# Line attention in an eight-layer kernel: q and k rows prepared earlier in the round, coordinates stored component by component, two kinds of copies moved to VectorE

**Trace summary.** The page is one execution under the profiler, slowest core; times in us unless marked ns, Lnnn a source line. Parts: engine busy times, 40 slices in busy tenths (PEclk is TensorE's granted clock), DMA queues, the critical chain, the costliest instruction groups (busy, mean ns, idle before and its releaser), DMA issues.

```text
span 776.3 us, 16640 instructions
## 1 busy us (share of the span) xinstructions
PE 594.7 (77%) x6220; PEld 391.8 (50%) x6220; DVE 513.8 (66%) x1350; ACT 404.8 (52%) x723; POOL 227.6 (29%) x300
## 2 busy tenths in 40 slices
PE   2899954734777878787876857798867899999865
PEld 2677742723334434443432336687745456556554
DVE  7989947573455645455451177899889767666785
ACT  4588849222767657676664764323067322222474
POOL 7345664130110102011000031377735411210253
PEclk9999985666999889898987968899999999999999
DMA  9401230002102011110201000000000000000012
GB/s 322 76 3 30 45 147 30 1 3 59 43 21 61 16 51 29 34 45 20 60 18 49 3 0 1 0 2 0 0 1 0 1 1 0 1 0 0 1 41 69
DMA packets 36494, 24.95 MB, mean 32 GB/s; under 512 B 19778, under 2 KB 34628, under 8 KB 36036
## 3 DMA queue, kind: packets, MB, share of 16 engines
q1 hardware_dynamic: 35772, 23.37, 10.6%
q10 hardware_dynamic: 648, 0.59, 0.3%
HBM read 10.32 MB, written 2.10 MB: 16 GB/s over the span
## 4 chain that ended last, share of the span: by engine, by line
PE 28%; issue 25%; DVE 20%; ACT 11%; DVEq 6%; POOLq 3%; SPq 3%; POOL 1%; DMA 1%; ACTq 0%
ACT z L387 4%; PE ps L1099 3%; PE ps L1094 3%; SPq L431 3%; ACT shared L1165 3%; DVEq L350 2%; DVE shared L1762 2%; POOLq L371 2%; DVE shared L1573 2%; DVE st L349 2%; PE ps L857 2%; PE ps L1085 2%; PE ps L1086 2%; PE ps L673 2%; PE ps L907 2%
## 5 line engine op out<-in xcount | busy, mean ns | idle before, releaser
L1258 ACT ACTIVATE shared<-ps 128x1024 f32<-128x1024 f32 x144 | 145.0, 1025 | 85.6 <-PE ps L836 84.6
L368 POOL TENSOR_TENSOR rstd<-arg,minus_half 128x4 f32<-128x4 f32 (+1 forms) x56 | 62.8, 1122 | 297.5 <-DVE arg L356 210.8
L387 ACT ACTIVATE z<-x_tile,shift,rstd 128x128 f32<-128x128 f32 (+1 forms) x192 | 78.2, 483 | 45.8 <-POOL shift L372 45.7
L857 PE MATMUL ps<-shared 128*32 128x512 f32 (+7 forms) x1024 | 89.2, 462 | 0.1
L829 PE MATMUL ps<-mask_add,ident_b 64*64 64x128 bf16 x576 | 37.2, 248 | 48.7 <-DMA shared<-shared 41.5
L829 PEld LDWEIGHTS ps<-mask_add,ident_b 64*64 64x64 bf16 x576 | 16.8, 106 | 87.6 <-DMA shared<-shared 33.4
L836 PE MATMUL ps<-shared 36*64 36x448 bf16 (+7 forms) x1024 | 60.0, 304 | 0.0
L857 PEld LDWEIGHTS ps<-shared 128*32 128x32 f32 x1024 | 27.6, 119 | 43.2 <-issue 37.4
L349 DVE BATCH_NORM_STATS2 st<-x_tile 128x6 f32<-128x128 f32 (+1 forms) x224 | 48.3, 277 | 0.0
L1595 DVE COPY shared<-ps 128x512 f32<-128x512 f32 x16 | 11.1, 691 | 56.0 <-PE ps L857 56.0
L564 POOL TENSOR_TENSOR shared<-shared 128x128 f32<-128x128 f32 x8 | 3.2, 399 | 152.9 <-ACT shared L1271 152.9
(11 more groups left out here) (191 smaller groups left out, 1422.5 us busy)
## 6 DMA issues: line engine op xcount, KB each, us to landing
shared<-shared SPq DMA_DIRECT2D x180, 48.0 KB
shared<-in_x_blocks SPq DMA_DIRECT2D x4, 512.0 KB, 6.4
x_tile<-in_x SPq DMA_DIRECT2D x1, 2048.0 KB, 11.3
shared<-shared SPq DMA_DIRECT2D x16, 128.0 KB, 2.8
shared<-in_zeros SPq DMA_DIRECT2D x2, 1024.0 KB, 6.0
out_x<-x_tile SPq DMA_DIRECT2D x8, 256.0 KB, 2.3
late<-in_dft_f SPq DMA_DIRECT2D x1, 768.0 KB, 4.5
shared<-shared ACTq DMA_DIRECT2D x12, 48.0 KB
```

Source lines behind the costliest of these rows:

```text
L368: ins = e.tensor_tensor(rstd[q][:, 0:k, :], arg[q][:, 0:k, :], minus_half[:, 0:k * NT].rearrange("p (k i) -> p k i", k=k), ALU.pow)
L387: ins = e.activation(z[q][:, i, :], x_tile[:, tile(seq(stage, b), i)], ACT.Identity, bias=shift[q][:, i:i + 1], scale=rstd[q][:, 0, i:i + 1])
L857: ins = e.matmul(bank(4)[32 * i:32 * i + 32, KB * j:T], v_pair[q][:, j, 4 * g + i, :], pr_, start=(j == 0), stop=(j == 4))
L1258: e.activation(dst, src, ACT.Exp, scale=SCALE).then_inc(s("p_ready"), 1)
```

**Starting point.**

| | before |
|---|---|
| time, median of 3 | 778.32 us (777.36 to 780.29) |
| the profiled execution | 778.39 us, span 776.3 us |
| TensorE matmuls, share of the span | 77% |
| VectorE, ScalarE, GpSimd | 66%, 52%, 29% |
| mean granted TensorE clock | 0.897 |
| one exponential of a unit (L1258), 18 a round | 1.02 us |
| 128x768 subtraction, square, reduction on VectorE (L1559, L1561, L1563) | 0.96, 0.96, 0.95 us |
| coordinate copy on ScalarE (L1231), two a batch | 0.60 us |
| value copy on ScalarE (L1239), two a batch | 0.58 us |

**Reference program.**

```python
def exterior(p1, p2):                      # six components of a line, unit length
    parts = [p1[..., i] * p2[..., j] - p1[..., j] * p2[..., i] for i, j in _PAIRS]
    L = jnp.stack(parts, axis=-1)
    n = jnp.maximum(jnp.linalg.norm(L, axis=-1, keepdims=True), 1e-12)
    return L / n
...
q1 = (x_bigram @ W1_q).reshape(B, T, H, 4)     # x_bigram: token and the token before it
q2 = (x_bigram @ W2_q).reshape(B, T, H, 4)
L_q = exterior(q1, q2)
k1 = (x @ W1_k).reshape(B, T, H, 4)
k2 = (x @ W2_k).reshape(B, T, H, 4)
L_k = exterior(k1, k2)
JL_k = L_k @ _J6.T                             # components reversed, two signs
attn = jnp.einsum('bqhc,bkhc->bhqk', L_q, JL_k) * scale
attn = softmax(where(causal, attn, -inf))
out = jnp.einsum('bhqk,bkhd->bqhd', attn, x @ W_v + b_v)
return out @ W_o + b_o                         # 16 heads of 8
```

**Change tried.** The rows of a batch are scaled one round earlier: the body of round b now scales batch b+2 at its end (`unit_rows(b + 2)`), where before it scaled b+1 in its middle. The transposes of batch b+1 follow units 0 and 1 instead of 6 and 7, its splits come at the beginning of VectorE's round, the projection of b+2 follows units 6 to 9 instead of 11 to 14, and its length guess unit 13 of the round before instead of unit 2. Coordinates, products and lines are stored with the component as the slower index, so the heads of a component lie side by side; the weights are permuted on the host to match, and the reduction over components becomes additions. The tiles `coord`, `m_a`, `m_b`, `line`, `rows_c` keep their sizes. The copies of coordinates and values move from ScalarE to VectorE. For batch 0 the squared lengths are formed within ffn0, and its 24 transfers are divided by halves between the queues of SyncE and ScalarE, before by sides. The normalisation of batch b+3 on ScalarE moves from unit 11 to unit 16.

```diff
@@ -180,11 +181,11 @@
         probs = [part([4, 1024]) for q in range(2)]
         assert feed_forward_end <= cursor[0]
         qkT = [part([PAIRS, 2 * T], BF16) for q in range(2)]
-        coord = part([2, 2 * NT * HEADS, 6])
-        m_a = part([2, NT * HEADS, COMPS])
-        m_b = part([2, NT * HEADS, COMPS])
-        line = part([2, NT * HEADS, COMPS])
-        rows_c = part([2 * NT * 2, COMPS, PAIRS])
+        coord = part([2, GROUPS, HALF_ROWS])
+        m_a = part([GROUPS, HALF_ROWS])
+        m_b = part([GROUPS, HALF_ROWS])
+        line = part([GROUPS, HALF_ROWS])
+        rows_c = part([GROUPS, HALF_ROWS])
         parts = part([2, 3, T], BF16)
         rest = part([T])
         len2 = part([2 * NT * HEADS])
@@ -420,13 +421,13 @@
             if upd[stage] > 0:
                 e.wait_ge(s("x_updated"), B * upd[stage])
 
-        def load_qk(e, b, side):
+        def load_qk(e, b, side, halves=(0, 1)):
 
             for x in range(3):
                 e.wait_ge(s("part_ready"), 6 * b + 3 * side + x + 1)
                 for slot in range(SLOTS):
                     if SLOT_PARTS[side][slot] == x:
-                        for half in range(2):
+                        for half in halves:
                             first = ROWS_B * half + COMPS * slot
                             e.dma_start(qkT[b % 2][first:first + COMPS, :, T * side:T * side + T],
                                         parts[HALF_ROWS * half:HALF_ROWS * (half + 1), side, x, :]).then_inc(s("qk_loaded"), 16)
@@ -480,9 +481,8 @@
             for b in range(B):
                 if b >= 2:
                     e.wait_ge(s("scored"), UNITS * (b - 1))
-                load_qk(e, b, 0)
-                if b >= 1:
-                    load_qk(e, b, 1)
+                for side in range(2):
+                    load_qk(e, b, side, (0, 1) if b > 0 else (0,))
             od = out.rearrange("(n p) c -> p n c", p=P)
             for b in range(B):
                 e.wait_ge(s("x_updated"), B * (len(ln_stages) - 1) + b + 1)
@@ -580,13 +580,13 @@
                     lengths(0, 0)
                     e.wait_ge(s("att_bias"), 1)
                     add_bias(0, 0)
+                    lengths(1, 1)
                     add_bias(1, 1)
 
                     def body(b, q):
-                        if inside(b + 1):
-                            lengths(b + 1, 1 - q)
                         if inside(b + 2):
                             add_bias(b + 2, q)
+                            lengths(b + 2, q)
                         if inside(b + 3):
                             ln_rstd(e, stage, b + 3, 1 - q)
                     pairs(e, body, fixed=True)
@@ -760,8 +760,10 @@
 
             def turn_z5(b, q):
                 e.wait_ge(s("z_ready"), B * upd["attn"] + b + 1)
-                if b > 0:
-                    e.wait_ge(s("coord_copied"), 2 * b)
+                if b == 1:
+                    e.wait_ge(s("coord_copied"), 2)
+                elif b > 1:
+                    e.wait_ge(s("k_split"), b)
                 for i in range(NT):
                     ins = e.transpose(bank(5)[:, P * i:P * i + P], z[q][:, i, :], ident[:, :])
                 ins.then_inc(s("turned"), 1)
@@ -769,8 +771,7 @@
             def project(b, q, half, tiles):
 
                 if tiles[0] == 2 * half:
-                    if half == 0:
-                        e.wait_ge(s("turn_bank_free"), nt + b + 3)
+                    e.wait_ge(s("turn_bank_free"), nt + b + 3)
                     if b > 0:
                         e.wait_ge(s(("q_split", "k_split")[half]), b)
                 rows = bank((7, 5)[half]).rearrange("p (v s i f) -> p v s i f", v=2, s=2, i=2)
@@ -784,7 +785,10 @@
                     ins.then_inc(s("coord_bank"), 1)
 
             def value_rows(b, q):
-                e.wait_ge(s("coord_copied"), 2 * b + 1)
+                if b == B - 1:
+                    e.wait_ge(s("q_split"), B)
+                else:
+                    e.wait_ge(s("coord_copied"), 2 * b + (3 if b > 0 else 1))
                 for j in range(NJ):
                     toks = zT[q][:, 1 + KB * j:1 + KB * j + KB]
                     e.matmul(bank(7)[0:KB, KB * j:KB * j + KB], toks, w_val[:, 0:KB], start=True, stop=True)
@@ -795,13 +799,13 @@
 
                 e.wait_ge(s("rows_ready"), b + 1)
                 if side == 0:
-                    e.wait_ge(s("v_copied"), 2 * b + 2)
+                    e.wait_ge(s("v_copied"), 2 * b if b > 0 else 2)
                 elif inside(b + 1):
-                    e.wait_ge(s("turn_bank_free"), nt + b + 4)
+                    e.wait_ge(s("coord_copied") if b > 0 else s("turn_bank_free"), 2 * b + 2 if b > 0 else nt + 4)
                 for i in range(NT):
                     n = 2 * (NT * side + i)
                     ins = e.transpose(bank((7, 5)[side])[0:2 * HALF_ROWS, P * i:P * i + P],
-                                      rows_c[:, n:n + 2, :, :].rearrange("p n c r -> p (n c r)"), ident[:, :])
+                                      rows_c[:, n:n + 2, :].rearrange("p n f -> p (n f)"), ident[:, :])
                 ins.then_inc(s(("q_turned", "k_turned")[side]), 1)
 
             def scores(b, q, u):
@@ -914,7 +918,7 @@
                             body(b, b % 2)
                             if b == 3:
                                 turn_z5(0, 0)
-                            if b == 5:
+                            if b == 4:
                                 project(0, 0, 0, (0, 1))
                                 project(0, 0, 1, (2, 3))
                 elif stage == "attn":
@@ -923,8 +927,8 @@
 
                     e.matmul(bank(4)[:, 0:C], b_v_wide[:, :], w_o[:, :], start=True, stop=False)
                     e.matmul(bank(4)[:, 0:C], ones_row[:, :], b_o_row[:, :], start=False, stop=True).then_inc(s("bias_bank"), 1)
+                    turn_z5(1, 1)
                     value_rows(0, 0)
-                    turn_z5(1, 1)
                     turn_side(0, 0)
                     turn_side(0, 1)
                     project(1, 1, 0, (0, 1))
@@ -935,53 +939,53 @@
                     def body(b, q):
                         first = b == 0
                         scores(b, q, 0)
+                        if inside(b + 1):
+                            turn_side(b + 1, 0)
                         if not first:
                             weigh(b - 1, 1 - q, 4, 0)
                         scores(b, q, 1)
+                        if inside(b + 1):
+                            turn_side(b + 1, 1)
                         if not first:
                             weigh(b - 1, 1 - q, 4, 1)
                         scores(b, q, 2)
                         if not first:
                             weigh(b - 1, 1 - q, 5)
-                        if inside(b + 1):
-                            value_rows(b + 1, 1 - q)
                         scores(b, q, 3)
+                        scores(b, q, 4)
                         if not first:
                             turn_pv(b - 1, 1)
-                        scores(b, q, 4)
                         if inside(b + 2):
                             turn_z5(b + 2, q)
                         scores(b, q, 5)
                         weigh(b, q, 0, 0)
                         scores(b, q, 6)
-                        if inside(b + 1):
-                            turn_side(b + 1, 0)
+                        if inside(b + 2):
+                            project(b + 2, q, 0, (0,))
                         weigh(b, q, 0, 1)
                         scores(b, q, 7)
-                        if inside(b + 1):
-                            turn_side(b + 1, 1)
+                        if inside(b + 2):
+                            project(b + 2, q, 0, (1,))
                         if not first:
                             turn_att(b - 1)
                         scores(b, q, 8)
+                        if inside(b + 2):
+                            project(b + 2, q, 1, (2,))
                         scores(b, q, 9)
+                        if inside(b + 2):
+                            project(b + 2, q, 1, (3,))
+                        weigh(b, q, 1, 0)
+                        scores(b, q, 10)
                         if not first:
                             out_rows(b - 1)
-                        weigh(b, q, 1, 0)
-                        scores(b, q, 10)
                         weigh(b, q, 1, 1)
                         scores(b, q, 11)
-                        if inside(b + 2):
-                            project(b + 2, q, 0, (0,))
                         scores(b, q, 12)
                         weigh(b, q, 2)
-                        if inside(b + 2):
-                            project(b + 2, q, 0, (1,))
+                        if inside(b + 1):
+                            value_rows(b + 1, 1 - q)
                         scores(b, q, 13)
-                        if inside(b + 2):
-                            project(b + 2, q, 1, (2,))
                         scores(b, q, 14)
```

(171 more changed lines are left out.)

**After the run.** The kernel now needs 3.3% less time.

| | before | changed |
|---|---|---|
| time, median | 778.26 us (777.36 to 780.29) | 752.89 us (750.59 to 754.42) |
| ratio, 95% interval | | 0.9669 (0.9641 to 0.9696) |
| the profiled execution | 778.39 us, span 776.3 us | 750.59 us, span 748.5 us |
| mean granted clock | 0.897 | 0.912 |
| last residual add of the attention stage starts | 457.2 us | 427.2 us |

The change takes 25.4 us off. The forecast was 746 us, within 733 to 760 us.

The account below looks back on a forecast made before the run. The prediction took a closed loop from length guess over scaling and 24 transfers back to the guess, 34.1 us, to bound attention rounds. Sum: 778.3 - 46 + 17 - 3 = 746 us, range 733 to 760 us.

Parts of the forecast that it names:

- 46 us less 17 us given back: At seven attention round boundaries, 7 x (4.5 + 2.1) = 46 us vanish; in-order waits return 7 x 2.4 = 17 us.
- the named wait: Late in a round, ScalarE asks for batch b+2's squared lengths behind unit 13 and waits 2 us for VectorE.
- The other half of the step: The normalisation behind unit 16 waits for GpSimd once more; together with ScalarE's wait, 2.4 us a round.
- roughly even: VectorE's work per round: gains about 2.6 us of copies, loses the strided scaling and the reduction; it isn't full.
- The first scores were to come 3 us sooner: At the attention stage's start, guess and scaling come earlier and the scaling is shorter: perhaps 3 us gained.
- Slower was given 0.03: In-order waits of TensorE or ScalarE outgrow 6.6 us a round and the clock falls; 7.5 us gives about 785 us.

**Why the forecast was right, and which of its steps were not.**

**The main cause: the transfers of q and k no longer end a round.** Attention works in eight rounds, one for each batch, each of 18 units (scores on TensorE, exponential on ScalarE). In the kernel before, the scores of a batch waited for 24 transfers, issued one after another at 0.72 us each, whose rows hung on a guess of the lengths made in the same round: a loop of about 34 us. Between rounds TensorE waited for it seven times, 3.7 to 4.5 us six times and 6.6 us the last, and then worked 4.6 us at half clock (the prediction took 4.2 us). With the rows ready a round ahead, that wait is 0.8 us in six rounds together, and a round that prepares a batch takes 30.4 us instead of 33.8 us. That the transfers made the round long is shown by the kernel before with only half of them for batches 2 to 7: 749.2 us against 777.9 us, 28.7 us less, as much as the change brings (25.4 us), while VectorE and ScalarE kept their order and their load. Making the loop cheaper without opening it brought nothing: with the component-major layout alone its scaling was 0.4 us shorter, and the kernel took 783.6 us against 777.9 us, slower; where these 5.7 us lie is not fully shown.

**The size, 46 us less 17 us given back.** The forecast was 29 us for the rounds; from the first exponential to the last residual add the profiles differ by 31.8 us. The prediction had 6.6 us of a round vanish (a wait of 4.5 us, and 2.1 us lost at half clock) and 2.4 us come back, which makes 29.7 us for a round that prepares a batch; it was 30.4 us, so by this sum about 3.2 us came back. The even sum hides uneven rounds: round 0 became 2.5 us longer, and round 6, with nothing to project, 11.2 us shorter, as it had the wait of 6.6 us.

**The wait that came back was another than the one named.** The prediction had ScalarE wait 2 us a round for the squared lengths: projection done 17 us into a round, 7.5 us more for VectorE, and ScalarE asking at 22.5 us. ScalarE waited 0.3 us. The 7.5 us were right (7.7 us), but the projection was done at 14.2 us and ScalarE asked at 21.5 us. TensorE waited 1.9 us instead, for a copy of a weighed sum out of PSUM that stands behind the squared lengths in VectorE's list, and the clock fell behind that wait: some 3 us at half clock in a round, 1.5 us lost. So the named wait failed, and that the term came near its size (2.4 us expected, about 3.2 us measured) was luck, by a neighbouring mechanism. The other half of the step, that the normalisation behind unit 16 waits for GpSimd, did not happen in these rounds either, but it was close behind: with the copy of the weighed sum moved ahead the kernel stayed at 751.1 us, because the normalisation then waited 1.3 to 1.6 us and the last exponential with it. Only with copy, statistics and rstd (the normalisation's factors) all moved ahead did it fall to 742.7 us, with rounds of 28.2 to 29.4 us, the first of them at a clock of 1.00.

**The copies were taken as no part of the gain, and that was wrong.** The change moves the copies of coordinates and values from ScalarE to VectorE. The prediction wrote "roughly even" for VectorE's work (it became 1.1 us more in a round) and gave the relief of ScalarE no term. With coordinate and value copies back on ScalarE (behind units 8, 10 and 13) the changed kernel took 772.4 us, 19.5 us more. The trace points not to ScalarE's load, which is then 22.8 us of a 33.6 us round, but to the place in its queue (no run tried another place): the second coordinate copy began 2.4 us after the projection had ended, behind two exponentials, while VectorE, idle at that moment, begins it after 0.04 us. The delay travelled down the lines to the copy of the weighed sum, and TensorE's wait for that grew from 1.9 to 4.3 us. The gain of 25 us thus is no sum of parts: the earlier rows make it possible, and prompt copies keep most of it from being given back.

**The first scores were to come 3 us sooner and came 4.2 us later**, counted from the first residual add of ffn0, the layer before the attention (48.9 us before, 53.1 us after). The scaling did become shorter, 1.10 instead of 2.49 us, but guess and scaling did not come earlier (guess at 163.9 against 162.9 us, scaling at 172.0 against 168.0 us). GpSimd has the guess of batch 0 at 164.6 us and takes it up at 169.9 us, because its list puts rstd of batch 2 first, and VectorE's statistics for that stand behind the value copy it now makes. With the lengths put first, the distance from the guess to the first exponential fell from 26.4 to 23.0 us. Behind that, VectorE does the whole preparation of batch 1 before the rounds, and then the copy of the bias, for which TensorE's first scores wait 7.3 us, until 188.2 us. ScalarE begins the guess for batch 1 only at 188.0 us, and its first exponential comes behind that, at 190.3 us. With 3 us expected to be gained and 4.2 us lost this term is 7.2 us off, the largest miss of the sum; the rounds made up 2.8 us of it, and the stages ahead and behind (-2.4 and +2.2 us) cancel. So the profiled spans differ by 27.8 us where 32 us were forecast; the medians, 25.4 us apart, lie 2.4 us below that.

**Slower was given 0.03**, for waits above 6.6 us a round. The kernel with its copies back on ScalarE shows how near a harmless-looking order comes to that: rounds of 32.4 to 33.6 us, with 5.5 us of the 25 us left.

The Trainium skill, "TensorE: Matmul & The Clock Gate", section "HAM oscillation — how this bites in real kernels", describes matmul bursts that each start at the low clock because a wait for a DMA comes before each. The traces agree: in the kernel before the clock is 0.50 at the start of each round, behind the wait for transfers, and with copy, statistics and rstd moved ahead it is 1.00 throughout a round of 28.2 us that has no such wait. But a wait for a DMA is not needed: in the changed kernel the clock fell behind waits of 1.9 us for a copy.

**What to carry to other kernels.**

Where a stage's round is longer than the busy time of every engine, look for the chain that returns to its own start a round later, and count it once round; moving one link a round ahead opens it, making a link cheaper may bring nothing. What you then gain is set by the next in-order list: for every value that one engine hands to another, ask what stands ahead of it in the producer's list, and add to an idle stretch of TensorE what the half clock behind it costs. When one relieved wait brings no time, look for a second chain that ends at the same place before dropping the theory.

**What the runs showed of the hardware.**

VectorE's products are stretched while GpSimd adds: the scaling of 128 x 768 elements took 2.49 to 2.53 us for the seven batches where GpSimd's addition of 128 x 512 elements ran beside it, and 1.54 us for the last one, where there was none (kernel before), and its three products in the new layout 2.15 us beside one and 1.09 us without. The Trainium skill, "GPSIMD Engine Reference", section "1. Specifications", lists the SBUF interfaces of GpSimd as shared with VectorE, with contention for VectorE instructions with two SBUF inputs; these products have two, and the trace agrees.

An earlier start of the work did not bring the clock back earlier. With the layout alone, scores at one boundary began 1.4 us sooner than in the kernel before, and both kernels were still at 0.50 until 326 us of their spans; the earlier start was spent at half clock. In the changed kernel each wait of 1.9 us for a copy was followed by some 3 us at 0.50; with copy and statistics moved ahead, where TensorE's longest wait in the same rounds is 1.1 us, two of four such rounds passed wholly at 1.00 and the other two at a mean of 0.97 and 0.98.
